# Relative attention: the subtraction of the row maximum on three engines, and a slot with its two halves interleaved

### What does this kernel compute?

```python
content = jnp.einsum('bhik,bhjk->bhij', q, k) / scale
offsets = jnp.clip(idx[None, :] - idx[:, None], -w, w) + w        # w = 128
rp = jnp.einsum('bhik,rk->bhir', q, Wr) + br
pos = jnp.take_along_axis(rp, jnp.broadcast_to(offsets, (b, h, s, s)), axis=-1)
attn = jax.nn.softmax(content + pos, axis=-1)
out = jnp.einsum('bhij,bhjk->bhik', attn, v)
```

### Which lines change?

The two heads of pair 1, which VectorE subtracted one after the other, are divided: ScalarE takes head 2 (as maximum minus score, in an activation with scale -1), VectorE head 3 (also negated), and ScalarE's exponential of pair 1 has the scale -1. TensorE's order in a slot was turn 0, turn 1, values, bias rows 0 and 1, scores 0 and 1; it is now scores 0, turn 0, values, bias rows 0, scores 1, bias rows 1, turn 1. The ring is listed in this order too, and ScalarE takes the exponential of pair 1 after the copies of the bias rows, followed by its subtraction. The tables of constants, the tiles and the number of buffers stay.

```diff
--- before.py
+++ after.py
@@ -3028,10 +3028,10 @@
 
     ring, misc_used = {}, {}
     for n in range(FIRST, LAST):
-        for kind, u in (("T", n), ("R", n + AHEAD), ("S", n + LEAD)):
-            for pair in range(2):
-                if live(u):
-                    ring[kind, u, pair] = len(ring)
+        for kind, u, pair in (("S", n + LEAD, 0), ("T", n, 0), ("R", n + AHEAD, 0), ("S", n + LEAD, 1),
+                              ("R", n + AHEAD, 1), ("T", n, 1)):
+            if live(u):
+                ring[kind, u, pair] = len(ring)
         if task(n):
             misc_used[task(n)] = len(misc_used)
     ring_order = list(ring)
@@ -3103,6 +3103,7 @@
         max_done = st.sem("max_done")
         shifted_p = st.sem("shifted_p")
         shifted_v = st.sem("shifted_v")
+        shifted_a = st.sem("shifted_a")
         turned_ready = st.sem("turned_ready")
         exp_done = st.sem("exp_done")
         values_ready = st.sem("values_ready")
@@ -3381,7 +3382,8 @@
                     if pair == 0:
                         pe.wait_ge(shifted_p, n + 1)
                     else:
-                        pe.wait_ge(shifted_v, 2 * n + 2)
+                        pe.wait_ge(shifted_a, n + 1)
+                        pe.wait_ge(shifted_v, n + 1)
                     for e in range(2):
                         for j in range(TILES):
                             ins = pe.transpose(ps[:, e, j * 128:(j + 1) * 128], t[:, n % 4, 2 * pair + e, j * 128:(j + 1) * 128],
@@ -3425,19 +3427,22 @@
                     ins.then_inc(misc_ready, 1)
 
                 for n in range(FIRST, LAST):
-                    for pair in range(2):
-                        if live(n):
-                            turned(n, pair)
+                    if live(n + LEAD):
+                        scores(n + LEAD, 0)
+                    if live(n):
+                        turned(n, 0)
                     if task(n):
                         misc(n)
                     if live(n - BEHIND):
                         values(n - BEHIND)
-                    for pair in range(2):
-                        if live(n + AHEAD):
-                            biases_of(n + AHEAD, pair)
-                    for pair in range(2):
-                        if live(n + LEAD):
-                            scores(n + LEAD, pair)
+                    if live(n + AHEAD):
+                        biases_of(n + AHEAD, 0)
+                    if live(n + LEAD):
+                        scores(n + LEAD, 1)
+                    if live(n + AHEAD):
+                        biases_of(n + AHEAD, 1)
+                    if live(n):
+                        turned(n, 1)
 
             @block.scalar
             def _(a_):
@@ -3460,8 +3465,14 @@
                     a_.wait_ge(turned_ready, 2 * n + pair + 1)
                     if n >= PTB:
                         a_.wait_ge(values_done, n - PTB + 1)
-                    a_.activation(pT[:, n % PTB, 2 * pair:2 * pair + 2], psR[ring["T", n, pair] % RING][:], ACT.Exp
+                    a_.activation(pT[:, n % PTB, 2 * pair:2 * pair + 2], psR[ring["T", n, pair] % RING][:], ACT.Exp,
+                                  scale=-1.0 if pair else 1.0
                                   ).then_inc(exp_done, 1)
+
+                def shift(n):
+                    a_.wait_ge(max_done, 4 * n + 3)
+                    a_.activation(t[:, n % 4, 2], t[:, n % 4, 2], ACT.Identity, bias=mx[:, n % 4, 2:3], scale=-1.0
+                                  ).then_inc(shifted_a, 1)
 
                 def gather(n):
 
@@ -3494,7 +3505,6 @@
                 for n in range(FIRST, LAST):
                     if live(n):
                         probabilities(n, 0)
-                        probabilities(n, 1)
                     if task(n):
                         misc(n)
                     if live(n - BEHIND) and (n - BEHIND) % 4 == 3:
@@ -3502,6 +3512,10 @@
                     if live(n + AHEAD):
                         take_biases(n + AHEAD, 0)
                         take_biases(n + AHEAD, 1)
+                    if live(n):
+                        probabilities(n, 1)
+                    if live(n + SHIFT):
+                        shift(n + SHIFT)
 
             @block.vector
             def _(v):
@@ -3593,10 +3607,9 @@
 
                 def shift(n):
 
-                    for g in (2, 3):
-                        v.wait_ge(max_done, 4 * n + g + 1)
-                        v.tensor_scalar(t[:, n % 4, g], t[:, n % 4, g], mx[:, n % 4, g:g + 1], None, ALU.subtract
-                                        ).then_inc(shifted_v, 1)
+                    v.wait_ge(max_done, 4 * n + 4)
+                    v.tensor_scalar(t[:, n % 4, 3], t[:, n % 4, 3], mx[:, n % 4, 3:4], -1.0, ALU.subtract, ALU.mult
+                                    ).then_inc(shifted_v, 1)
 
                 for n in range(FIRST, LAST):
                     if task(n):
```

### Where does the old version spend its time?

The page is one execution under the profiler, slowest core; times in us unless marked ns, Lnnn a source line. Parts: engine busy times, 40 slices in busy tenths (PEclk is TensorE's granted clock), DMA queues, the critical chain, the costliest instruction groups (busy, mean ns, idle before and its releaser), DMA issues. The chain is left out here.

```text
span 4919.6 us, 77235 instructions
## 1 busy us (share of the span) xinstructions
PE 3340.6 (68%) x26231; PEld 2158.0 (44%) x26270; DVE 2694.7 (55%) x6795; ACT 1713.1 (35%) x3357; POOL 1934.8 (39%) x2130
## 2 busy tenths in 40 slices
PE   7916888987948853898985866264446644888655
PEld 4913666665745641343432654262246431222334
DVE  4525999996424654545442657253336524777661
ACT  1703555552532111544441213041024112666411
POOL 4855555452763434333321435450144341111114
PEclk9957999997978975999996987576557656999765
DMA  4536888884441041223213023330043332111134
GB/s 146 87 69 204 264 246 255 263 254 156 104 56 42 14 136 54 64 53 72 54 43 91 7 55 101 120 55 27 30 120 80 92 81 83 56 61 57 58 85 93
DMA packets 478913, 490.19 MB, mean 100 GB/s; under 512 B 48294, under 2 KB 436333, under 8 KB 476205
## 3 DMA queue, kind: packets, MB, share of 16 engines
q1 hardware_dynamic: 399980, 407.81, 27.6%
q0 software_dynamic: 75104, 71.31, 8.2%
q10 hardware_dynamic: 3456, 6.29, 0.3%
HBM read 304.13 MB, written 211.44 MB: 105 GB/s over the span
## 5 line engine op out<-in xcount | busy, mean ns | idle before, releaser
L3280 POOL TENSOR_TENSOR a_t<-a_t,a_mx 128x1024 f32<-128x1024 f32 x128 | 242.3, 1893 | 352.2 <-DVE a_mx L3563 352.0
L1704 DVE TENSOR_REDUCE a_mx<-a_psR 128x2 f32<-128x1024 f32 x256 | 300.9, 1219 | 100.5 <-PE a_psR L1543 89.3
L3463 ACT ACTIVATE a_pT<-a_psR 128x1024 f32<-128x1024 f32 x256 | 256.5, 1023 | 238.5 <-PE a_psR L3387 236.8
L1635 ACT ACTIVATE a_pT<-a_psR 128x1024 f32<-128x1024 f32 x256 | 260.9, 1024 | 220.2 <-PE a_psR L1561 216.6
L3563 DVE CUSTOM_DVE_ANT_0 a_t<-a_psR,a_pos 128x512 f32<-128x512 f32 x512 | 321.9, 682 | 25.9 <-PE a_psR L3361 17.5
L3387 PE MATMUL a_psR<-a_ident,a_t 128*128 128x128 f32 x2048 | 282.2, 288 | 55.1 <-DVE a_mx L3563 54.2
L3387 PEld LDWEIGHTS a_psR<-a_ident,a_t 128*128 128x128 f32 x2048 | 232.4, 146 | 111.3 <-DVE a_mx L3563 72.4
L4338 POOL DMA_INDIRECT X<-m_ys,m_xi x156 | 245.0, 1570 | 54.3 <-issue 44.7
L1230 DVE TENSOR_REDUCE a_mx<-a_psR 128x1 f32<-128x512 f32 (+1 forms) x256 | 147.4, 618 | 174.0 <-PE a_psR L1012 173.5
L938 POOL TENSOR_SCALAR_AFFINE_SELECT a_pT<-a_pT 128x256 f32<-128x256 f32 (+1 forms) x192 | 104.1, 542 | 340.6 <-ACT a_pT L1117 339.1
L1117 ACT ACTIVATE a_pT<-a_psR 128x384 f32<-128x384 f32 (+1 forms) x384 | 181.1, 523 | 117.2 <-PE a_psR L1032 101.7
(11 more groups left out here) (550 smaller groups left out, 8917.6 us busy)
## 6 DMA issues: line engine op xcount, KB each, us to landing
PR<-a_rp SPq DMA_DIRECT2D x128, 512.0 KB, 5.1
a_pos<-PR SPq DMA_DIRECT2D x64, 768.0 KB, 6.6
a_pos<-PR SPq DMA_DIRECT2D x64, 512.0 KB, 5.6
a_spreadi<-INV SPq DMA_DIRECT2D x32, 512.0 KB, 8.3
XS<-in_XS_fill_dram SPq DMA_DIRECT2D x6, 2574.0 KB, 12.8
m_xs<-XS SPq DMA_DIRECT2D x24, 528.0 KB, 5.5
r_wgu<-in_L_wgu_dram SPq DMA_DIRECT2D x64, 192.0 KB, 2.4
XR<-in_XR_fill_dram SPq DMA_DIRECT2D x2, 5070.0 KB, 19.1
```

The lines of the kernel that those rows point to most:

```text
L1635: a_.activation(pT[:, n % PTB, 2 * pair:2 * pair + 2], psR[x % RING][:], ACT.Exp).then_inc(exp_done, 1)
L1704: v.tensor_reduce(mx[:, u // 4 % 2, u % 4, 2 * pair:2 * pair + 2], psR[x % RING][:], AX.X, ALU.max, negate=True).then_inc(max_done, 1)
L3280: pool.tensor_tensor(t[:, n % 4, 0:2], t[:, n % 4, 0:2], bc(mx[:, n % 4, 0:2], T), ALU.subtract).then_inc(shifted_p, 1)
L3463: a_.activation(pT[:, n % PTB, 2 * pair:2 * pair + 2], psR[ring["T", n, pair] % RING][:], ACT.Exp).then_inc(exp_done, 1)
```

### What were the times without the change?

| what | value |
|---|---|
| median of 3 runs | 4902.43 us |
| profiled execution, its time | 4921.25 us |
| profiled execution, its span | 4919.6 us |
| TensorE busy over the span | 3340.6 us (68%) |
| VectorE busy | 2694.7 us (55%) |
| ScalarE busy | 1713.1 us (35%) |
| GpSimd busy | 1934.8 us (39%) |
| GpSimd's subtractions in this stage | 128 of 1.893 us, the first at 419.4, the last at 1141.4 us |

### What was predicted before the run?

VectorE and TensorE were both taken as near their limit in the relative attention stage; afterwards TensorE's 5.45 us sets the slot. From 5.7 us that saves 0.25 us times 128, 32 us, giving 4870 us, range 4830 to 4920.

### Did it help?

The kernel now needs 2.2% more time.

The changed kernel took 5020.04 us (median, 5008.01 to 5024.24) and the kernel before 4904.51 us (4898.69 to 4926.91). The ratio is 1.0225, with a 95% interval of 1.0203 to 1.0247: 2.25% slower, about 115 us. The profiled execution has a span of 5022.6 us, 103 us more than before.

What follows compares the result with a forecast made beforehand.

Steps and rivals of the forecast that it cites:

- TensorE needs 5.15 us per slot and 0.3 us of waits, and sets the slot at 5.45: Relative attention stage: TensorE's 5.15 us of work plus about 0.3 us of waits and handovers set each slot at 5.45 us.
- the sum: Per attention slot, VectorE's path of 4.0 plus 0.8 us against TensorE's 5.15 plus 0.3 us; the longer sets it.
- VectorE's relief: In each slot VectorE loses one 0.86 us subtraction, the other shrinks to 0.5; work falls to 4.0 us, ScalarE gains 0.6.
- The wait between the two score pairs, 0.8 us: Pair 1 can be multiplied only when VectorE has read pair 0, so VectorE idles about 0.8 us per slot.
- The gain, 32 us: Relative attention stage: the slot falls from 5.7 to 5.45 us, 0.25 us times 128 slots, 32 us.
- The slot of 5.7 us: Length of each of 128 relative attention slots before the change, from 421 max passes, four a slot, in 600 us.
- The way to a slower time: Both score-buffer waits fall on TensorE in full, behind VectorE's bias corrections: slot 6.0 us, kernel 4940 us; chance 0.12.

### Why was the prediction wrong?

The main cause of the measured outcome is the new order of the slot (TensorE's work, with the ring and ScalarE's exponentials in the same order). It makes two results late that others wait for. The first is the turned outputs of the block before, which VectorE's side work (normalising these outputs, adding the value bias) wants at the head of its slot. The second is the bias rows, which need a round trip through DRAM. With the new order alone, both subtractions left on VectorE, the kernel took 5024.85 us, 2.3% more than before. With the new order kept, VectorE's side work put last and the bias rows made one slot earlier, it took 4893.87 us, 0.3% less than before. Each remedy alone recovered part (4970.49 and 4984.61 us); together they recovered more than the sum of the two.

- **That TensorE needs 5.15 us per slot and 0.3 us of waits, and sets the slot at 5.45: this step failed.** A slot took 6.52 us (828.5 us between the first and last of GpSimd's 128 subtractions, over 127). From 780 to 1000 us TensorE was busy for 198 of 220 us, 5.86 us per slot for the same matmuls. So of 0.83 us more per slot, 0.71 are matmuls that ran longer, at a granted clock of 0.81 to 0.92, and only 0.12 idle. From 450 to 1110 us (busy 587 of 660 us before, 596 in the changed kernel) it is 5.05 and 5.90 us per slot, and the longer matmuls are all of it. The waits were the origin: with both late results mended in the same order, TensorE was back at 5.13 us per slot, at 0.97 to 1.00, and the slot at 5.44 us. How much of the loss is the clock by itself, no run separates.
- **Missing from the sum: what VectorE's side work waits for.** The sum counted how long that work takes, not its wait. VectorE did its slot in program order: in the timeline the corrections of the bias start at 809.67 us, behind the reciprocal that had waited 1.71 us, and the max passes behind them. The wait before the reciprocal grew from 11.6 to 83.4 us, and of the 14 us by which a period of 16 slots grew, 12 lie in the four with outputs. With scores 1 moved ahead of the turned outputs it grew to 157.3 us and the kernel took 5119.32 us. In the old order, where the work hardly waits, putting it last changed little (4918.96 us, 0.2% more than before).
- **Missing from the sum: when bias rows leave.** In the new order they leave 2.9 us later in the slot. In the changed kernel this hides behind the first wait (the waits for the rows' DMA on VectorE are 22 of 660 us); with the side work's wait gone they rise to 47. With the side work last, making the rows a slot earlier then took about 75 us off (4970.49 to 4893.87 us; 1.0119 to 0.9968 of the kernel before). An earlier start wasn't tried in the old order, where the DMA's waits are 27 of 660 us, so how much of these 75 us it would bring there too stays open.
- **VectorE's relief: right, a little less than forecast.** The remaining subtraction fell to a median of 487 ns and a mean of 564 (0.5 us were forecast), and VectorE to about 4.2 us per slot, by 71 of 110 us busy, where 4.0 were forecast. ScalarE's takes 0.71 us as a median where 0.6 was estimated. That the long subtractions were those that overlap GpSimd's was read rightly: before, the first of a slot's two overlapped it in all 128 slots, took 1105 to 1182 ns and ended 0.28 us after it; the second took a median of 476 ns. The Trainium skill (SBUF — State Buffer, "SBUF: two separate sides") says that the pair of ports which VectorE and GpSimd share is an exclusive lock, held by whichever instruction starts first until it ends. The trace agrees, by the 0.28 us after GpSimd's end in every one of the 128 slots. The Trainium skill (ScalarE: Activation LUTs, "What ACT_TABLE_LOAD costs") gives 280 ns plus 0.833 ns per column for an activation with a bias operand, about 706 ns by estimate for 512; the trace has 713.
- **The wait between the two score pairs, 0.8 us: near in size, wrong in weight.** It is 0.78 us in the timeline; as a mean VectorE waited 1.3 us per slot for scores (121.7 us in 91 slots). But with the two late results mended it still waits 135 of 660 us for scores, and the kernel is faster than before. With most of that wait removed too, by scores 1 going ahead of the values, the kernel took 4884.07 us (4881.70 to 4884.56) against 4893.87 (4892.12 to 4900.51): that wait is worth some 10 us.
- **The gain, 32 us: there is one, but it was sized too high.** The subtraction on three engines in the old order took 4894.56 us against 4910.08 us, 0.33% faster, with VectorE's remaining subtraction still at 999 ns. The new order with both late results mended took 4893.87 us against 4911.55 us, 18 us less, though its slot of 5.44 us is the 5.45 of the sum. The slot of 5.7 us that the gain was counted from was read in an execution of 4921.25 us, 17 us above the median, so it may have been a little long; no run shows how much.
- **The way to a slower time** was named as TensorE waiting for score buffers with the corrections ahead of them, 6.0 us per slot and 4940 us. Such waits are there (1.95 us at 812.09 in the timeline), but what made them long was the side work and the bias rows, and the slot went to 6.52 us.

### What carries over to other kernels?

When the order of one engine's work is changed, go through everything that the other engines wait for from it, rare side work included, and compare for each when it is now made and when its consumer's turn for it comes; the busy sums don't show that. Work that heads a slot should be work whose input is surely there, and a result with a long round trip (here a store and a load through DRAM) should be started early in the slot, or a slot sooner. When a wait is removed and the time doesn't follow, look at which wait took its place before calling the wait harmless.

### What did the runs show of the hardware?

TensorE's stalls showed in the traces less as idle time than as slower matmuls. In the same two stretches of 110 us (780 to 1000 us) TensorE was about 90% busy before, about 90% in the changed kernel and 94% in the one with both late results mended, with granted clocks of 0.92 to 0.95, 0.81 to 0.92 and 0.97 to 1.00. After an idle wait of 1.95 us, up to 812.09, eight transposes at 813.02 still took 1.09 us, at a granted clock of 1.00; the eight at 814.89 took 1.97, at 0.51.

VectorE's 128x512 f32 subtraction took a median of 487 ns in the changed kernel. Where it overlapped GpSimd's, it ended 0.28 us after it as a median, and the later it began, the shorter it was: in all 128 slots of the kernel before it began 1.00 to 1.07 us after GpSimd's and took 1105 to 1182 ns, and in all 128 with the subtraction on three engines in the old order it began 1.11 to 1.18 us after and took 996 to 1071 ns.
